# Two dense passes of a graph network: the first pair of blocks taken source chunk by source chunk, and twelve more neighbourhood gathers in preparation

**Profiler page.** How to read it: one execution, slowest core, us unless ns; L and a number is a source line. 1 busy time by engine, 2 the same in 40 slices (tenths; PEclk the granted TensorE clock), 3 DMA queues, 4 the chain that set the end, 5 groups by cost and what they waited for, 6 DMA issues and landing times.

```text
span 10351.7 us, 226040 instructions
## 1 busy us (share of the span) xinstructions
PE 8514.6 (82%) x64328; PEld 7195.8 (70%) x64329; DVE 6377.7 (62%) x13543; ACT 2725.2 (26%) x6328; POOL 6313.3 (61%) x6640
## 2 busy tenths in 40 slices
PE   4777777777777777759999998888888888888888
PEld 3555555555555555559999997777777777777777
DVE  7888888888888888841112223455555555555556
ACT  1444444444444444400000001111111111111110
POOL 5777777777777777630000005777777777777773
PEclk6778777877788788779999996577877788777779
DMA  3455555555555555469989994245555555555557
GB/s 86 152 171 168 165 164 172 168 164 170 169 167 177 168 174 171 161 231 355 356 336 376 378 377 142 66 134 146 146 144 148 148 146 147 146 146 148 144 147 233
DMA packets 916676, 1942.30 MB, mean 188 GB/s; under 512 B 204802, under 2 KB 604640, under 8 KB 865762
## 3 DMA queue, kind: packets, MB, share of 16 engines
q1 hardware_dynamic: 676304, 1603.67, 44.4%
q0 software_dynamic: 213392, 325.18, 13.4%
q10 hardware_dynamic: 26626, 9.63, 0.3%
HBM read 1493.04 MB, written 444.79 MB: 187 GB/s over the span
## 4 chain that ended last, share of the span: by engine, by line
POOL 47%; issue 24%; PE 20%; DMA 4%; DVE 3%; POOLq 1%; ACT 1%; DVEq 0%; ACTq 0%; SPq 0%
POOL rows L677 27%; POOL rows L735 19%; PE ps L2079 16%; DMA rows<-r_table,idx 3%; PE ps L2178 1%; POOL big L727 1%; DVE act L1555 1%; PE ps L1952 1%; POOL near_got L673 1%; DMA rows<-q_table,idx 0%; PE ps L1901 0%; DVE big L1136 0%; PE ps L1994 0%; PE ps L2064 0%; PE ps L2051 0%
## 5 line engine op out<-in xcount | busy, mean ns | idle before, releaser
L677 POOL DMA_INDIRECT rows<-q_table,idx x3232 | 3057.8, 946 | 985.0 <-issue 977.7
L735 POOL DMA_INDIRECT rows<-r_table,idx x3128 | 2963.1, 947 | 960.9 <-issue 916.7
L2079 PE MATMUL ps<-big,ring 128*128 128x195 bf16 (+1 forms) x19208 | 1703.5, 248 | 137.7 <-DVE big L1433 124.7
L2079 PEld LDWEIGHTS ps<-big,ring 128*128 128x128 bf16 x19208 | 1660.6, 98 | 156.7 <-DVE big L1433 79.4
L824 ACT CAST xh<-ps 128x784 f32 (+1 forms) x1616 | 1339.2, 829 | 1402.0 <-PE ps L1994 1360.9
L2156 PE MATMUL ps<-act,oh 128*128 128x128 f32 x6256 | 1202.4, 352 | 591.6 <-DVE big L1653 560.6
L2156 PEld LDWEIGHTS ps<-act,oh 128*128 128x128 f32 x6256 | 1016.1, 247 | 739.9 <-DVE big L1653 656.3
L1555 DVE TENSOR_TENSOR act<-ps,rows 128x512 f32<-128x512 f32 x782 | 540.4, 691 | 1516.2 <-DMA rows<-r_table,idx 1322.9
L1314 DVE TENSOR_TENSOR oh_hot<-ps,codes 128x1568 bf16<-128x1568 f32 x809 | 1425.2, 1762 | 0.0
L902 ACT ACTIVATE act<-act 128x512 f32<-128x512 f32 x782 | 492.3, 629 | 3312.0 <-DVE act L1555 3312.0
L1952 PE MATMUL ps<-big,ohT 128*128 x9708 | 1290.0, 215 | 5.1 <-DVE ohT L1290 4.9
(11 more groups left out here) (309 smaller groups left out, 7881.8 us busy)
## 6 DMA issues: line engine op xcount, KB each, us to landing
ring<-adjacency SPq DMA_DIRECT2D x196, 1792.0 KB, 8.3
big<-adjacency SPq DMA_DIRECT2D x626, 448.0 KB, 7.8
ring<-adjacency SPq DMA_DIRECT2D x196, 1344.0 KB, 8.2
adjacency<-xh SPq DMA_DIRECT2D x202, 896.0 KB
adjacency<-xh SPq DMA_DIRECT2D x202, 672.0 KB
rel_row<-step_rel SPq DMA_DIRECT2D x405, 256.0 KB
scan_table<-big SPq DMA_DIRECT2D x404, 256.0 KB
rows<-q_table,idx POOLq DMA_INDIRECT x3232
```

The lines of the kernel that those rows point to most:

```text
L677: nc.gpsimd.indirect_dma_start(out=rows0[:, s, k, :], out_offset=None, in_=q_table, in_offset=bass.IndirectOffsetOnAxis(idx[:, s, k:k + 1] ...
L735: nc.gpsimd.indirect_dma_start(out=rows[:, s, k, :], out_offset=None, in_=r_table, in_offset=bass.IndirectOffsetOnAxis(idx[:, s, k:k + 1], ...
L2079: ins = mm(ps[:, k // 2, 0:3 * width], RING["adj"][:, k // 2, source, :], t[:, source, :, :].rearrange("p k f -> p (k f)"), start=source = ...
```

**Old kernel.**

| what | value |
|---|---|
| time before, median of 3 (lowest to highest) | 10359.79 us (10357.05 to 10364.07) |
| profiled execution: its own time, span | 10353.56 us, 10351.7 us |
| busy PE / DVE / ACT / POOL | 82% / 62% / 26% / 61% |
| chain that ended last: POOL, issue, PE | 47%, 24%, 20% |
| chain by line: gathers L677, gathers L735, dense matmuls L2079 | 27%, 19%, 16% |
| l1a in full flow (4860 to 5200 us): PE busy, granted clock, DMA share | 340.00 of 340.00 us, 1.00, 0.94 |
| first normalisation: squares L1169, sum of squares L1171 on DVE | start at 120.85 and 127.69 us, 6.61 and 6.60 us |

**Task.**

```python
h = jnp.maximum(_layernorm(x), 0.0)
# layer 0: message MLP, maximum over the target's edges
h0 = jax.nn.relu(jnp.concatenate([x_i, x_j - x_i], -1) @ W1 + b1) @ W2 + b2
out = jax.ops.segment_max(h0, dst, num_segments=n)
# layer 1: two mean aggregations, one after the other
h = relu(mean(x[src]) @ W1_l + b1 + x @ W1_r)
out = mean(h[src]) @ W2_l + b2 + h @ W2_r
# layer 2: edge MLP with edge attributes, mean by target, node MLP
# layer 3: segment_sum(feat[src], dst)
```

**Patch.** Preparation: 46 neighbourhoods are gathered ahead of the loop, 13 of them as soon as their positions are known (`group_idx` 1, now raised ahead of the squares), before the first windows; the loop keeps 52. The squares of the first normalisation move to other words of `big`. Dense passes: in l1a and l1b both blocks of the first pair take each source chunk as it comes. In l1a the first halves of pair 1's two blocks follow after chunks 9 and 11, into PSUM banks 5 and 6; their second halves and pair 2 follow as straight code, and the loop begins at pair 3. The loads are put in the order of that use; in l1b pair 1's first halves are loaded ahead of `edges`.

```diff
@@ -105,9 +105,11 @@
 TAIL_UNITS = BLOCKS - UNITS
 TAIL_STATIC = TAIL_UNITS - 6 * STRIPS
 DONE_TILE = SLOT * (CYCLE + LAG - 2)
-NEAR_EARLY = 34
+NEAR_EARLY = 46
+NEAR_FIRST = 13
 NEAR_LOOPED = BLOCKS - NEAR_EARLY
 NEAR_A_WAIT = 3
+AHEAD_AT = (9, 11)
 MAP_COLS = 416
 MAP_MMS = MAPPED // MAP_COLS
 
@@ -210,6 +212,7 @@
 
         p_split = split(D, BLOCKS + 1)
         squares = big[:, 0:BLOCKS * D].rearrange("p (g f) -> p g f", f=D)
+        first_squares = big[:, ACC_WORDS:ACC_WORDS + BLOCKS * D].rearrange("p (g f) -> p g f", f=D)
 
         rows0 = rows[:, :, :, :].rearrange("p s k f -> p (s k f)").rearrange("p (n k f) -> p n k f", n=DEPTH, f=D)
         ps = ctx.enter_context(nc.psum_tensor("ps", [PART, 8, 512], F32))
@@ -545,18 +548,23 @@
 
                 used = DENSE[layer] * 2 * BLOCKS
 
-                def half(b, k, first):
-                    if not first:
+                def half(b, k, first, after=None):
+                    if after is not None:
+                        sp.wait_ge(S("adj_used"), used + after)
+                    elif not first:
                         sp.wait_ge(S("adj_used"), b * 2 + (used + k - 3))
                     sp.dma_start(RING["adj"][:, k // 2, FIRST_B[k % 2]:FIRST_B[k % 2] + COUNT_B[k % 2], :].rearrange("p h j -> p (h j)"),
                                  adjacency[k % 2][bass.ds(b + k // 2, 1), :, :].rearrange("o p f -> (o p) f")
                                  ).then_inc(S(f"adj_half{k}"), 16)
                 for k in range(4):
                     half(0, k, layer != "l1b")
-                if layer == "l1b":
-                    sp.wait_ge(S("piece"), 4 * 2 * CHUNKS)
-                    sp.dma_start(edges, A["edges_T"].rearrange("k p t -> p k t")).then_inc(S("ends_spread"), 16)
-                with sp.Fori(1, HALF_B) as i:
+                order = [(1, 0), (1, 2), (2, 0), (2, 2), (1, 1), (1, 3), (2, 1), (2, 3)] if layer == "l1a" else [(1, 0), (1, 2), (1, 1), (1, 3)]
+                for n, (i, k) in enumerate(order):
+                    half(i * 2, k, False, n + 1)
+                    if layer == "l1b" and n == 1:
+                        sp.wait_ge(S("piece"), 4 * 2 * CHUNKS)
+                        sp.dma_start(edges, A["edges_T"].rearrange("k p t -> p k t")).then_inc(S("ends_spread"), 16)
+                with sp.Fori(1 + len(order) // 4, HALF_B) as i:
                     for k in range(4):
                         half(i * 2, k, False)
 
@@ -696,7 +704,9 @@
 
 
             pool.wait_ge(S("group_idx"), 1)
-            normed, near_next = 0, NEAR_LOOPED
+            near_early(NEAR_LOOPED, NEAR_LOOPED + NEAR_FIRST)
+            pool.wait_ge(S("group_idx"), 2)
+            normed, near_next = 0, NEAR_LOOPED + NEAR_FIRST
             for c in range(REAL_CHUNKS):
                 last_word = (c + 1) * 2 * PART - 1
                 free = 1 if last_word < BLOCKS * D else (last_word // D - BLOCKS) // CH + 1
@@ -806,7 +816,7 @@
                         nc.scalar.copy(GRP["near_cur"][:, :], GRP["near_i"][:, bass.ds(b, 1)])
                 nc.scalar.copy(idx[:, s, :], src_st[:, bass.ds(b * (DEPTH * SLOT) + s * SLOT, SLOT)]).then_inc(S("l0_idx"), 1)
 
-            act.wait_ge(S("group_idx"), 1)
+            act.wait_ge(S("group_idx"), 2)
             for s in range(DEPTH):
                 indices0(0, s)
 
@@ -1154,7 +1164,7 @@
                 dve.wait_ge(S("nodes_counted"), 1)
                 link(vec.tensor_copy(MP["upto_node"][:, 1:], ps[:, 7, 0:BLOCKS]))
                 dve.sem_inc(S("grains_counted"), 1)
-                vec.tensor_scalar(GRP["near_i"][:, 0:BLOCKS], MP["upto_node"][:, 1:], 1.0, 0.0, ALU.subtract, ALU.max)
+                vec.tensor_scalar(GRP["near_i"][:, 0:BLOCKS], MP["upto_node"][:, 1:], 1.0, 0.0, ALU.subtract, ALU.max).then_inc(S("group_idx"), 1)
 
             def windows_placed():
                 dve.wait_ge(S("nodes_counted"), 2)
@@ -1166,9 +1176,9 @@
                 link(vec.tensor_scalar(small[:, 0, :], small[:, 0, :], 1.0 / D, None, ALU.mult))
                 link(vec.tensor_tensor(h_sb[:, :, :], x_sb[:, :, :], broadcast(small[:, 0, :], [PART, BLOCKS, D]), ALU.subtract))
                 nodes_placed()
-                link(vec.tensor_tensor(squares, h_sb[:, :, :], h_sb[:, :, :], ALU.mult))
+                link(vec.tensor_tensor(first_squares, h_sb[:, :, :], h_sb[:, :, :], ALU.mult))
                 windows_placed()
-                vec.tensor_reduce(small[:, 1, :], squares, AX, ALU.add).then_inc(S("variance"), 1)
+                vec.tensor_reduce(small[:, 1, :], first_squares, AX, ALU.add).then_inc(S("variance"), 1)
                 dve.wait_ge(S("deviation"), NORMS.index(layer) + 1)
                 link(vec.reciprocal(small[:, 3, :], small[:, 2, :]))
 
@@ -1493,8 +1503,8 @@
                 if not isinstance(i, int):
                     dve.wait_ge(S("l1_nodes"), i)
                 for b in range(2):
-                    dve.wait_ge(S("adj_used"), i * 4 + 2 * b + 2)
-                    vec.tensor_reduce(PAIR["sums"][:, b, :], ps[:, b, 0:3 * (D + 1)].rearrange("p (k f) -> p f k", k=3), AX, ALU.add
+                    dve.wait_ge(S("adj_used"), i * 4 + (6 - 2 * i if isinstance(i, int) and i < 2 else 2 * b + 2))
+                    vec.tensor_reduce(PAIR["sums"][:, b, :], ps[:, 5 + b if isinstance(i, int) and i == 1 else b, 0:3 * (D + 1)].rearrange("p (k f) -> p f k", k=3), AX, ALU.add
                                       ).then_inc(S("adj_summed"), 1)
                 dve.wait_ge(S("adj_summed"), i * 2 + 2)
                 vec.tensor_scalar(PAIR["inv"], PAIR["sums"][:, :, D:D + 1].rearrange("p b o -> p (b o)"), 1.0, None, ALU.max
@@ -1518,7 +1528,7 @@
                 pair = bass.ds(i * 2, 2)
                 x, norm, cen = x_sb[:, pair, :], [TURN["norm"][:, k, :] for k in range(4)], TURN["cen"]
                 for b in range(2):
-                    dve.wait_ge(S("adj_used"), i * 4 + (DENSE["l1b"] * 2 * BLOCKS + 2 * b + 2))
+                    dve.wait_ge(S("adj_used"), i * 4 + (DENSE["l1b"] * 2 * BLOCKS + (4 if isinstance(i, int) and i == 0 else 2 * b + 2)))
                     vec.tensor_reduce(TURN["sums"][:, b, :], ps[:, b, 0:3 * D].rearrange("p (k f) -> p f k", k=3), AX, ALU.add
                                       ).then_inc(S("adj_summed"), 1)
                 dve.wait_ge(S("adj_summed"), i * 2 + (DENSE["l1b"] * BLOCKS + 2))
@@ -1597,7 +1607,9 @@
             chain[1] = chain[0]
             with dve.If(bad == 0):
                 node_pair(0)
-                with dve.Fori(1, HALF_B) as i:
+                node_pair(1)
+                z_pair(0)
+                with dve.Fori(2, HALF_B) as i:
                     node_pair(i)
                     z_pair(i - 1)
                 z_pair(HALF_B - 1)
@@ -2074,15 +2086,55 @@
                         pe.wait_ge(S("adj_summed"), i * 2 + (DENSE[layer] * BLOCKS + k // 2 - 1))
                     for h in range(COUNT_B[k % 2]):
                         source = FIRST_B[k % 2] + h
-                        if first and k < 2 and layer != "l3" and source % CH == 0:
-                            pe.wait_ge(S("piece"), 4 * (DENSE[layer] * CHUNKS + 1 + source // CH))
                         ins = mm(ps[:, k // 2, 0:3 * width], RING["adj"][:, k // 2, source, :],
                                  t[:, source, :, :].rearrange("p k f -> p (k f)"),
                                  start=source == 0, stop=source == BLOCKS - 1)
                     ins.then_inc(S("adj_used"), 1)
-                for k in range(4):
-                    half(0, k, True)
-                with pe.Fori(1, HALF_B) as i:
+
+                def ahead(i, k):
+                    pe.wait_ge(S(f"adj_half{k}"), i * 16 + (DENSE[layer] * HALF_B * 16 + 16))
+                    for h in range(COUNT_B[k % 2]):
+                        source = FIRST_B[k % 2] + h
+                        ins = mm(ps[:, 5 + k // 2, 0:3 * width], RING["adj"][:, k // 2, source, :],
+                                 t[:, source, :, :].rearrange("p k f -> p (k f)"),
+                                 start=source == 0, stop=source == BLOCKS - 1)
+                    ins.then_inc(S("adj_used"), 1)
+
+                def chunks():
+                    for c in range(CHUNKS):
+                        for k in range(4):
+                            if c * CH == FIRST_B[k % 2]:
+                                pe.wait_ge(S(f"adj_half{k}"), DENSE[layer] * HALF_B * 16 + 16)
+                        pe.wait_ge(S("piece"), 4 * (DENSE[layer] * CHUNKS + 1 + c))
+                        for b in range(2):
+                            for source in range(c * CH, (c + 1) * CH):
+                                ins = mm(ps[:, b, 0:3 * width], RING["adj"][:, b, source, :],
+                                         t[:, source, :, :].rearrange("p k f -> p (k f)"),
+                                         start=source == 0, stop=source == BLOCKS - 1)
+                            if (c + 1) * CH in (FIRST_B[1], BLOCKS):
```

(23 more changed lines are left out.)

**Estimate beforehand.** It took GpSimd to bound layer 0's loop, TensorE l1a after its last chunk, and pair 1's load wait and matmuls l1b. Gains of 15 + 10 + 5 = 30 us gave 10,330 us, range 10,312 to 10,348.

**After the run.** The edit hardly moved the run time (-0.23%).

The changed kernel takes 10333.16 us (median of 12 runs, 10331.04 to 10336.82), the kernel before, beside it, 10356.47 us (12 runs, 10354.76 to 10364.07): 23.3 us less, a ratio of 0.9977 with a 95% interval of 0.9969 to 0.9984. The profiled spans are 10329.1 us after and 10351.7 us before.

The account below looks back on a forecast made before the run.

Parts of the forecast that it names:

- Which engine binds the loop: Loop of layer 0: GpSimd binds it at 1.25 us a gather; twelve neighbourhood gathers leave it, 15.0 us.
- That the gathers fit into idle time: Preparation: 13 gathers need 16.2 us; GpSimd idles 37.48 us until the first normalised chunk, positions known some 19 us before.
- First dense pass: l1a: 203 matmuls move before the last chunk, 17.5 us off the path; 7.5 us lost, so 10 us remain.
- 7.5 us for a new wait and the slower restart: l1a, after the last chunk: pair 1's second halves land in up to 8.2 us; slower-clock restart 19.68 us instead of 17.5.
- The feared way to a slower end: l1a: 56 early matmuls take 10.6 us where 6.5 are free, delaying the last chunk; 10,368 us; slower's chance 0.04.
- Second dense pass: l1b, pair 1: first halves loaded before, wait for a smaller half, 56 matmuls (4.8 us) done meanwhile: 5 us.

**Why the prediction came out right in the whole and wrong in one part.**

The forecast was 10,330 us in a range of 10,312 to 10,348, as a sum of 15 us for the loop of layer 0, 10 us for the first dense pass and 5 us for the second. The kernel took 10333.16 us instead of 10356.47: 23.3 us less, not 30. **The main cause is idle time filled on two engines ahead of the point at which each becomes the one that binds: about 11 us by GpSimd gathers in preparation, about 10 us by TensorE matmuls between the chunks of the first dense pass.** The second pass gave 1.4 us.

- **Which engine binds the loop: right.** GpSimd issues a gather every 1.25 us with no waits but 0.30 us ahead of each, before and after. The loop shrank from 4121.9 to 4106.9 us, 15.0 us for twelve gathers, as forecast; that it fits to the tenth is luck, as five other executions with the same count of gathers took 4107.0 to 4111.9 us.
- **That the gathers fit into idle time: the term was mis-sized.** I reckoned 13 gathers at the loop's price, 16.2 us, ahead of the first normalised chunk. They took 22.2 us (122.09 to 144.31), for the first one took 7.14 us beside VectorE's product of two SBUF operands (121.74 to 128.43 us). So the windows began 4.3 us late and the loop 4.0 us late (0.97 us of this is preparation as a whole, which ran that much later in the profile after, ahead of any changed instruction), and 11.0 us of the 15 were left at the last gather. With the squares on ScalarE the same gather took 0.95 us. The Trainium skill, "SBUF — State Buffer", section "SBUF: two separate sides", says that the port pair that VectorE and GpSimd share is an exclusive lock, which a VectorE instruction with two SBUF inputs holds to its end against a GpSimd operation that reads SBUF. The trace agrees, with 7.14 us for the gather under the product (a gather reads its row numbers `near_i` from SBUF) and 0.94 us for each of those under the one-input reduction that followed.
- **Why the loop got shorter is not why the kernel did.** With the same 46 neighbourhoods in preparation, but none of them ahead of the windows, the loop was as short (4108.5 us) and the kernel took 10345.8 us, 12.6 us above the changed one. In that kernel GpSimd works nearly without a break from the first window to the end of the loop (besides the 0.30 us ahead of a gather it stood idle 2.7 us there), so a gather that is moved within that stretch gains nothing; one that is moved ahead of it does. The preparation alone, with the passes of before, took 10343.81 us against 10356.67.
- **First dense pass: right in size, in part by luck.** Forecast were 203 matmuls, 17.5 us, off the path behind the last chunk, less 7.5 us for a new wait and the slower restart, 10 us in all. From the last chunk of that pass to the first of the next it took 877.2 us instead of 887.0: 9.8 us (876.2 to 878.6 us in all four kernels with the early matmuls, 886.5 and 887.0 in the two with the pass of before). The wait was 6.77 us, and 42 matmuls behind it took 6.58 us where the next 42 took 3.79, so 2.8 us went to the slower clock (granted 0.53 over these 42, 1.00 behind them); TensorE had stood idle before them. The 7.5 us don't come out of the two terms named for them: up to 8.2 us for the landing, which is the profile page's median and not its highest, and 19.68 - 17.5 = 2.2 us for the restart make 10.4 us. The two measured 6.77 + 2.8 = 9.6 us. But the slow restart of before, 2.2 us, fell away, which the forecast didn't count: 17.5 + 2.2 - 9.6 = 10.1 us. The feared way to a slower end, early matmuls at the slow rate that hold up the last chunk, did not come about: the two lots of 56 took 5.62 and 6.27 us and not 10.6, and the last chunk came as much earlier as the loop ended, 11.0 us. Without the early pair, with both blocks still taken by chunk, it took 880.5 us: the second block by chunk is worth 6.5 us and the early pair 3.3 us (1.9 to 4.3 against the four kernels that have it), though the early pair is the larger share of the matmuls (112 of 203). Its 9.7 us are mostly given back, because its second halves can't be loaded before the last chunk, and without it the same 56 matmuls of a first half fill that wait.
- **Second dense pass: this step failed.** I compared the half that pair 1 waits for with the one that it had waited for, and took the smaller one to land sooner. I also read the 14.10 us from that load's issue to its landing as waiting, where TensorE worked through most of it and stood idle for 5.84 us. But the two first halves that are now loaded ahead of the edges use the same DMA engines in the same microseconds. Before, 3136 + 1792 KB had to land between the edges' issue at 5437.82 us and the matmuls at 5452.78 us, 15.0 us. After, 2 x 1792 + 3136 + 1344 = 8064 KB had to land between 5412.56 us, the issue of the first, and 5436.00 us: 23.4 us at 344 KB a us, with the DMA engines busy nearly throughout (share 0.95 over these 24 us, and 1.01 at 427 GB/s from 5420 to 5436 us). TensorE did 56 matmuls early and then waited 10.36 us. With 42 matmuls behind the wait (5.44 us) and not 98 (10.83 us), 5.4 us were saved, but the wait ended 34.3 us after the first chunk of the pass instead of 30.3: 1.4 us were left of 5. In this pass, too, the second block was now taken by chunk, for which the forecast had no term: the chunks ended 18.6 us after the first one instead of 24.5, and the later landing took it all. With the edges behind all four halves the wait was 2.61 us and another of 1.24 us at the next pair, and the pass took 857.7 us from its first chunk instead of 864.2 (865.0 in three other kernels with the same second pass).
- **What stays open.** With the squares on ScalarE the loop began 5.7 us earlier, but in the one profile taken ended only 0.7 us earlier, since its gathers came a little slower (4111.9 us for the loop, where the five other kernels with 52 neighbourhood gathers in it have 4106.9 to 4110.8). Its gathers were slower in the later, unchanged loop of 3128 as well, 3922.1 us instead of 3915.2, so this looks like a trait of that execution and not of the moved squares; with one execution it stays open whether those microseconds can be had at the end. The 1.4 us of the second pass are as uncertain: three other kernels with the same second pass gained 0.5 to 0.6 us there.

**What to carry to other kernels.**

Work that is moved on an engine that never rests afterwards gains only the idle time that it fills: look for the last idle time of that engine ahead of the stretch, and price the moved work there, beside what runs at that moment, not at its price in the loop. A load that is put ahead of others delays them by its bytes once the DMA engines are full; count all bytes that must land between the release and the use, not the size of the load that is waited for last. Matmuls done early are worth only what the next load that can't be early leaves of them.

**What the runs showed of the hardware that was not expected.**

One GpSimd gather that started 0.35 us into a 6.69 us product of two SBUF operands on VectorE took 7.14 us, that is until 0.8 us after the product's end; with that product on ScalarE (5.43 us there) it took 0.95 us. And a single core's loads ran at 427 GB/s for 16 us with the DMA engines full, above the 355 GB/s of the steady first pass, where TensorE set the pace (busy 340.00 of 340.00 us).
